# Loading the query and key weights first, filler products during the loads, three activation tables, the GroupNorm affine in VectorE steps, and a new order list

## The diff under test

- The load of the first weights is split: the query and key weights (512 KB) go first, then the tokens, the columns of vectors, the constants, and the value and output weights.
- TensorE issues 44 filler products of 128 x 128 bf16 ahead of its wait for the query and key weights. The bias product moves from the front into the first `out` step, and its addition on VectorE into the first `out_resid`.
- The choice of activation table was between two sets; it is now planned over the list with a third, `exp_and_others`, which holds the exponential and the tanh.
- ScalarE's step `gn_out` (two operations a group: times `gn_w`, plus `gn_b`) is gone. `gn_norm` on VectorE becomes two operations that multiply by `gn_w` too, and `gate` adds `gn_b` in place of its factor 0.5, which is put once into the output weights.
- The whole order list is new, with ten filler steps (61 products counted in `WARM`) where there were nine (62).

```diff
...
-WARM = [10, 13, 10, 3, 7, 2, 4, 11, 2]
+WARM = [7, 5, 13, 4, 5, 6, 2, 5, 11, 3]
...
 RUN = [(int(g), n) for n, g in (x.split(":") for x in (
-    "k0:0 q:0 mask:0 max0:0 s0_centre:0 k1:0 k0_out:0 q_out:0 k1_out:0 score0:0 v0:0 exp0:0 v1:0 probT0:0 score1:0 "
-    "score2:0 seed0:0 seed1:0 pnorm0:0 pv0:0 recip0:0 v0_out:0 v1_out:0 probT0_out:0 probT1:0 pv1:0 score3:0 max1:0 "
-    "exp1:0 pnorm1:0 pnorm2:0 probT2:0 recip1:0 pv0_out:0 probT1_out:0 max2:0 exp2:0 probT2_out:0 pv2:0 pv1_out:0 q:1 "
...
-    "scan5:7 spread3:7 seed6:7 spread4:7 spread5:7 read5:7 kv3:7 scan6:7 kv4:7 seed7:7 kv5:7 wkv2:7 warm2:7 kv6:7 "
-    "fk_sq:6 kv7:7 read6:7 scan7:7 read7:7 gn_sq:7 wkv3:7 warm3:7 add_y0:7 next_state:7 add_y1:7 spread6:7 ysq_sum:7 "
-    "gvar:7 warm4:7 spread7:7 gn_norm:7 gn_rstd:7 gn_out:7 gate:7 wo:7 warm5:7 x2:7 x2_sum:7 ln2_mean:7 warm6:7 "
-    "ln2_cent:7 sq2_sum:7 ln2_var:7 warm7:7 store:6 ln2_sq:7 ln2_rstd:7 ln2_norm:7 ln2_shift:7 fr:7 load_resid:7 fk:7 "
-    "warm8:7 ln2_out:7 fv:7 store:7 fk_sq:7 fr_tanh:7 x3:7"
+    "q:0 mask:0 k0:0 k1:0 q_out:0 score0:0 k0_out:0 v0:0 k1_out:0 exp0:0 v1:0 probT0:0 score1:0 score2:0 pv0:0 "
+    "pnorm0:0 max0:0 s0_centre:0 v0_out:0 recip0:0 v1_out:0 probT0_out:0 probT1:0 exp1:0 pnorm1:0 score3:0 pv1:0 "
+    "pnorm2:0 max1:0 probT2:0 pv2:0 seed0:0 q:1 probT1_out:0 recip1:0 pv0_out:0 exp2:0 probT2_out:0 max2:0 recip2:0 "
...
+    "scan5:7 read5:7 scan6:7 add_y0:7 seed7:7 gate_g:7 read6:7 scan7:7 spread2:7 kv3:7 rg_tanh:7 kv4:7 read7:7 fv:6 "
+    "warm3:6 kv5:7 kv6:7 kv7:7 x3:6 add_y1:7 gn_sq:7 wkv3:7 warm4:7 spread3:7 ysq_sum:7 spread4:7 spread5:7 spread6:7 "
+    "spread7:7 gvar:7 warm5:7 gn_norm:7 gn_rstd:7 gate:7 wo:7 warm6:7 load_resid:7 next_state:7 x2:7 x2_sum:7 "
+    "ln2_mean:7 warm7:7 store:6 ln2_cent:7 sq2_sum:7 ln2_var:7 warm8:7 ln2_sq:7 ln2_rstd:7 ln2_norm:7 ln2_shift:7 "
+    "store:7 fr:7 fk:7 warm9:7 fv:7 ln2_out:7 x3:7 fk_sq:7 fr_tanh:7"
...
         _free[_b] = max(KEY[_g, DRAINER[_u]], KEY[_g, _n])
+
+
+SETS = {"ln": ("natural_log_exp_and_others",), "exp": ("natural_log_exp_and_others", "exp_and_others"),
+        "tanh": ("exp_and_others", "gelu_apprx_tanh_and_others"), "gelu": ("gelu_apprx_tanh_and_others",)}
+NEEDS = {"inv_rms": "ln", "ln1_rstd": "ln", "gn_rstd": "ln", "ln2_rstd": "ln", "decay_exp": "exp", "maa1_tanh": "tanh",
+         "dec_tanh": "tanh", "rg_tanh": "tanh", "fr_tanh": "tanh",
+         **{f"exp{_i}": "exp" for _i in range(NCH)}, **{f"gelu{_i}": "gelu" for _i in range(4)}}
+
+
+LOADS, _first, _sets = {}, None, []
+for _g, _n in RUN:
+    if _n in NEEDS:
+        _both = [x for x in _sets if x in SETS[NEEDS[_n]]]
+        if not _both:
+            _first, _both = (_g, _n), SETS[NEEDS[_n]]
+        _sets = _both
+        LOADS[_first] = _sets[0]
...
+            a = W_AT["v"][0]
+            sp.dma_start(wt[:, 0:a], weights[:, 0:a]).then_inc(s["qk_loaded"], 16)
+            load_h(0)
             sp.dma_start(cols[:, :], vectors).then_inc(s["cols_loaded"], 16)
-            load_h(0)
-            sp.dma_start(wt[:, 0:W_CUT[1]], weights[:, 0:W_CUT[1]]).then_inc(s["w_loaded0"], 16)
             sp.dma_start(con[:, :], consts).then_inc(s["const_loaded"], 16)
+            sp.dma_start(wt[:, a:W_CUT[1]], weights[:, a:W_CUT[1]]).then_inc(s["w_loaded0"], 16)
             load_mask(0)
...
-            hold(pe, "cols_loaded", 16)
-            hold(pe, "w_loaded0", 16)
-            for c in range(DC):
-                mm = dense(banks[0][:, c:c + 1], w("o"), c, lambda kc: col("v_b", kc))
-            mm.then_inc(s["vb_full"], 1)
-            hold(pe, "outb_ready", 1)
+            hold(pe, "ones_ready", 1)
+            for _ in range(44):
+                nc.tensor.matmul(banks[7][:, 0:P], ones_bf[:, :], ones_bf[:, :], start=True, stop=True)
+            hold(pe, "qk_loaded", 16)
+
+            def value_bias(t):
+                hold(pe, "cols_loaded", 16)
+                hold(pe, "w_loaded0", 16)
+                for c in range(DC):
+                    mm = dense(t[:, c:c + 1], w("o"), c, lambda kc: col("v_b", kc))
+                mm.then_inc(s["vb_full"], 1)
...
                     hold(pe, "h_loaded", at("h_loaded", g, 16))
+                    hold(pe, "w_loaded0", 16)
                     for i in range(2 * half, 2 * half + 2):
...
             def out_mm(g):
+                if g == 0:
+                    free(pe, "out1", g)
+                    value_bias(tile("out1", g))
                 pe.wait_ge(s["attn_ready"], at("attn_ready", g, NCH))
...
                     free(pe, f"out{c}", g)
+                    if c == 1:
+                        hold(pe, "outb_ready", 1)
                     dense(tile(f"out{c}", g)[:, :], w("o"), c, lambda kc: attn[:, :, kc, :]).then_inc(s["out_full"], 1)
...
             def wo(g):
+                hold(pe, "ro_ready", 1)
                 pe.wait_ge(s["yg_ready"], at("yg_ready", g, 2))
...
             hold(act, "qb_ready", 1)
-            loaded = []
-
-            def table(name):
-                if loaded[-1:] != [name]:
-                    loaded.append(name)
-                    nc.scalar.preload_act_table_set(name)
-
+            def table(step, g):
+                if (g, step) in LOADS:
+                    nc.scalar.preload_act_table_set(LOADS[g, step])
...
-                    table("natural_log_exp_and_others")
+                    table(f"exp{ch}", g)
...
-                table("gelu_apprx_tanh_and_others")
+                table("maa1_tanh", g)
...
             def dec(g):
-                table("gelu_apprx_tanh_and_others")
+                table("dec_tanh", g)
                 act.wait_ge(s["dec_full"], at("dec_full", g, 1))
...
             def decay(g):
-                table("natural_log_exp_and_others")
+                table("decay_exp", g)
                 hold(act, "zeros_ready", 1)
...
             def gn_rstd(g):
-                table("natural_log_exp_and_others")
+                table("gn_rstd", g)
                 hold(act, "xn2_ready", at("xn2_ready", g - 1, 1))
...
-            def gn_out(g):
-                act.wait_ge(s["yn_ready"], at("yn_ready", g, 1))
-                for c in range(DC):
-                    nc.scalar.activation(y[:, c, :], y[:, c, :], ACT.Identity, scale=col("gn_w", c), bias=col("gn_b", c))\
-                        .then_inc(s["ya_ready"], 1)
-
             def ln2_sq(g):
...
             def ln2_rstd(g):
-                table("natural_log_exp_and_others")
-                hold(act, "yn_ready", at("yn_ready", g, 1))
+                table("ln2_rstd", g)
+                hold(act, "yn_ready", at("yn_ready", g, 2))
                 act.wait_ge(s["var2_full"], at("var2_full", g, 1))
...
                      "rk_out": k1_out, "rv_out": v1_out, "rr_out": r_out, "rg_tanh": rg, "ln1_sq": ln1_sq, "ln1_out": ln1_out,
-                     "gn_sq": gn_sq, "gn_out": gn_out, "ln2_sq": ln2_sq, "ln2_out": ln2_out, "fr_tanh": fr, "fk_sq": fk}
+                     "gn_sq": gn_sq, "ln2_sq": ln2_sq, "ln2_out": ln2_out, "fr_tanh": fr, "fk_sq": fk}
             for ch in range(NCH):
...
-            hold(dve, "vb_full", 1)
-            nc.vector.tensor_tensor(out_b[:, :], banks[0][:, 0:DC], cols[:, V_AT["out_b"]:V_AT["out_b"] + DC], ALU.add)\
-                .then_inc(s["outb_ready"], 1)
-
             def fold_mlp1():
...
                 f.then_inc(s["rv_ready"], 1)
+                nc.vector.tensor_scalar(w("ro"), w("ro"), 0.5, None, ALU.mult).then_inc(s["ro_ready"], 1)
...
                 if g == 0:
+                    hold(dve, "vb_full", 1)
+                    nc.vector.tensor_tensor(out_b[:, :], tile("out1", g)[:, 0:DC], cols[:, V_AT["out_b"]:V_AT["out_b"] + DC], ALU.add)\
+                        .then_inc(s["outb_ready"], 1)
                     fold_mlp1()
...
                 dve.wait_ge(s["x2_ready"], at("x2_ready", g, 2))
-                dve.wait_ge(s["yn_ready"], at("yn_ready", g, 1))
+                dve.wait_ge(s["yn_ready"], at("yn_ready", g, 2))
                 nc.vector.tensor_tensor(rstd_t[:, :], x[:, g % 3, 0, :], x[:, g % 3, 1, :], ALU.add).then_inc(s["x2sum_ready"], 1)
...
                 dve.wait_ge(s["y_ready"], at("y_ready", g, 2))
-                nc.vector.tensor_tensor(y[:, :, :], y[:, :, :], both(rstd_t[:, :]), ALU.mult).then_inc(s["yn_ready"], 1)
+                for c in range(DC):
+                    nc.vector.scalar_tensor_tensor(out=y[:, c, :], in0=y[:, c, :], scalar=col("gn_w", c), in1=rstd_t[:, :],
+                                                   op0=ALU.mult, op1=ALU.mult).then_inc(s["yn_ready"], 1)
...
                 for c in range(DC):
-                    dve.wait_ge(s["ya_ready"], at("ya_ready", g, c + 1))
-                    nc.vector.scalar_tensor_tensor(out=y[:, c, :], in0=y[:, c, :], scalar=0.5, in1=g_sb[:, c, :], op0=ALU.mult,
+                    dve.wait_ge(s["yn_ready"], at("yn_ready", g, c + 1))
```

(17 more changed lines are left out.)

## What the kernel has to compute

```python
q = latents @ q_w + q_b                      # 16 heads of 16
kv = concat([x, latents]) @ kv_w + kv_b
attn = softmax(where(mask, q k^T / DH, -inf)) @ v
attn_out = attn @ out_w + out_b + residual
x1 = gelu(rmsnorm(attn_out) @ mlp_w1 + b1) @ mlp_w2 + b2 + residual
# RWKV layer
xa = ln(x1); sx = shift(xa) - xa
t = tanh((xa + sx * maa_x) @ maa_w1); mw, mk, mv, mr, mg = t @ maa_w2
w = exp(-exp(time_decay + tanh(xw @ decay_w1) @ decay_w2))
r, k, v = xr @ Wr.T, xk @ Wk.T, xv @ Wv.T; g = silu(xg @ Wg.T)
out_l = r_l . (faaaa * k_l v_l + s);  s = k_l v_l + w_l * s      # 64 steps, 32 heads of 8
y = groupnorm(out) * gn_w + gn_b             # mean and variance over each head
x = x1 + (y * g) @ Wo.T
xc = ln(x); sxc = shift(xc) - xc
return x + sigmoid(xr2 @ fWr.T) * (square(relu(xk2 @ fWk.T)) @ fWv.T)
```

## Baseline

| what | before |
|---|---|
| median of 3 runs | 1102.54 us (1100.74 to 1103.86) |
| the profiled execution, its own time | 1099.41 us |
| its span | 1097.6 us |
| TensorE products busy | 978.9 us (89%), 5156 instructions |
| VectorE busy | 794.2 us (72%), 1062 instructions |
| ScalarE busy | 610.0 us (56%), 1677 instructions |
| GpSimd busy | 424.3 us (39%) |
| activation table loads (L790) | 60, 1283 ns each, 77.0 us |
| mean granted TensorE clock | 0.965 |

### One profiled run, no edit

One profiled execution on the slowest core, in us unless ns is written; L12 is line 12 of the kernel. 1 busy time (PEld: TensorE's weight loads), 2 busy tenths in 40 slices (PEclk: granted clock), 3 DMA queues, 4 the chain that ended last, 5 costly groups with the idle time before them and its releaser, 6 DMA issues. The chain is left out here.

```text
span 1097.6 us, 14793 instructions
## 1 busy us (share of the span) xinstructions
PE 978.9 (89%) x5156; PEld 497.4 (45%) x5156; DVE 794.2 (72%) x1062; ACT 610.0 (56%) x1677; POOL 424.3 (39%) x292
## 2 busy tenths in 40 slices
PE   6799799979998899979998799988999889979676
PEld 3545454445434544354444454444444553423443
DVE  1532549977896778866779769768797779978952
ACT  3854865397336874296634874467642985246022
POOL 0410473247232483227332373324631267216300
PEclk9999899999999999989998999989999989989899
DMA  8200144313451063322442035500741027307500
GB/s 300 72 1 1 49 56 64 57 47 46 55 77 49 1 96 50 50 68 37 59 84 65 1 40 64 108 14 1 107 69 19 2 31 115 51 0 96 76 2 19
DMA packets 28186, 60.39 MB, mean 55 GB/s; under 512 B 2928, under 2 KB 4048, under 8 KB 27728
## 3 DMA queue, kind: packets, MB, share of 16 engines
q1 hardware_dynamic: 28112, 59.45, 31.2%
HBM read 21.69 MB, written 4.19 MB: 24 GB/s over the span
## 5 line engine op out<-in xcount | busy, mean ns | idle before, releaser
L1370 POOL TENSOR_TENSOR st<-vb,k_sb 128x1008 f32<-128x1008 f32 x64 | 165.0, 2589 | 274.2 <-PE bank L714 202.3
L1338 POOL TENSOR_TENSOR work<-work,precip 128x512 f32<-128x512 f32 x128 | 133.0, 1066 | 286.1 <-DVE precip L1083 285.9
L824 ACT ACTIVATE work<-bank,nmax 128x128 f32<-128x128 f32 x512 | 179.5, 409 | 73.3 <-DVE nmax L1074 41.5
L1246 DVE TENSOR_TENSOR_SCAN st<-wsh,st 128x512 f32<-128x512 f32 x128 | 188.6, 1518 | 6.7 <-POOL st L1370 5.7
L824 ACT ACTIVATION_READ_ACCUMULATOR work<-bank,nmax 128x1 f32 x512 | 127.3, 249 | 0.0
L1348 POOL TENSOR_TENSOR ring<-ring,xa 128x512 f32<-128x512 f32 x80 | 100.8, 1291 | 53.4 <-DVE ring L1182 47.7
L487 PE MATMUL bank<-kT,wt 128*128 128x512 f32 x256 | 113.9, 596 | 1.6 <-DVE kT L1140 1.5
L487 PE MATMUL bank<-ring,wt 128*128 128x512 f32 x256 | 115.0, 597 | 0.1
L603 PE MATMUL bank<-work,wt 128*128 128x512 f32 x256 | 112.7, 595 | 0.0
L1074 DVE TENSOR_REDUCE nmax<-bank 128x4 f32<-128x512 f32 x128 | 79.3, 680 | 32.1 <-PE bank L543 32.0
L1257 DVE TENSOR_TENSOR st<-st,r_sb 128x1024 f32<-128x1024 f32 x64 | 95.5, 1503 | 0.5
(11 more groups left out here) (130 smaller groups left out, 1473.3 us busy)
## 6 DMA issues: line engine op xcount, KB each, us to landing
vb<-v_sb SPq DMA_DIRECT2D x128, 256.0 KB, 6.2
h<-in_tokens SPq DMA_DIRECT2D x8, 1024.0 KB, 5.6
x<-in_xres SPq DMA_DIRECT2D x8, 512.0 KB, 7.7
result<-xr SPq DMA_DIRECT2D x8, 512.0 KB, 7.2
wt<-in_weights SPq DMA_DIRECT2D x1, 2656.0 KB, 20.5
mask_i<-in_mask SPq DMA_DIRECT2D x8, 256.0 KB, 6.1
wt<-in_weights SPq DMA_DIRECT2D x1, 2048.0 KB, 14.8
wt<-in_weights SPq DMA_DIRECT2D x1, 1024.0 KB, 7.4
```

The costliest lines, as they stand in the source:

```text
L824: e = nc.scalar.activation(prob[:, r, i, :], tile(f"score{ch}{r}", g)[:, i * KEYS:(i + 1) * KEYS], ACT.Exp, bias=nmax[:, ch % 2, r, i:i + ...
L1246: scan = nc.vector.tensor_tensor_scan(part(g, n)[:, j, :], wsh[:, c, :, :].rearrange("p b t -> p (b t)"), part(g, n)[:, j, :], 0.0, ALU.mu ...
L1338: nc.gpsimd.tensor_tensor(prob[:, r, :, :], prob[:, r, :, :], precip[:, ch % 2, r, :].unsqueeze(2).broadcast_to([P, CB * DC, KEYS]), ALU.m ...
L1370: nc.gpsimd.tensor_tensor(part(g, n).rearrange("p j (b t) -> p j b t", b=GB)[:, :, :, 1:T], spread[:, :, :, 0:T - 1], k_of, ALU.mult).then ...
```

## On the chip

Change in run time: -1.3%.

| what | before | after |
|---|---|---|
| median of 3 runs | 1102.54 us | 1091.20 us (1090.57 to 1092.30) |
| ratio of after to before | | 0.9872, 95% interval 0.9834 to 0.9910 |
| the profiled execution, its own time | 1099.41 us | 1092.30 us |
| its span | 1097.6 us | 1090.5 us |
| TensorE products busy | 978.9 us | 982.3 us |

The two medians alone give 0.9897, which lies inside the interval of the ratio. The two traces differ by 7.1 us of span, less than the medians do, as the profiled execution of before was a quick one.

The account below looks back on a forecast made before the run. The prediction took TensorE to bound the kernel, with VectorE taking over near the end. Gains of 4 + 1.5 + 3 + 1 + 2 = 11.5 us from 1102.5 gave about 1091 us, between 1076 and 1103 us 8 times in 10.

Parts of the forecast that it names:

- TensorE bounds the kernel, and ScalarE does not: In the middle, TensorE is busy for 92 us of every 100, at a granted clock of 0.98, and ScalarE for 64.
- The start lies on the path: At the start, smaller first loads and the moved bias product gain about 4 us, fillers ahead about 1.5 us.
- The 1.5 us for the fillers: At the start, fillers keep TensorE at work, so the first 24 products, 11.95 us, come near 10.3 us: about 1.5 us.
- The freed ScalarE: In steady work, dropped GroupNorm operations and perhaps 15 table loads free some 30 us of ScalarE, counted as 3 us.
- The end of the last group: In the last group, removing the affine hop between the normalisation and the gate, which waited 0.95 us, gains about 1 us.
- The new list, 2 us: In the middle and at the end, the new order gains 2 us, as TensorE idles only 8 us of 100.

## Looking back

### Why the prediction was right

The forecast was 1091 us, and 1091.2 us were measured. It was right in its time, and that it came so close is luck: two terms of its sum were wrong in opposite directions.

What made the kernel faster is the new order list together with the removal of ScalarE's GroupNorm step, in the steady groups in the middle. Five groups' worth of work, 3056 products of TensorE, took 628.5 us before and 616.8 us after, and 47.7 and 38.1 us of this were without a product. With everything but the new list the same work took 632.2 us, 47.1 us of them without a product, and the ratio was 0.9969 where the whole change has 0.9872. With everything but the start-up part the work took 616.7 us, 38.1 us without a product, and the ratio was 0.9901. With everything but the removal of the GroupNorm step 42.4 us were without a product, and the ratio was 0.9923. The granted TensorE clock rose with it: its mean was 0.962 to 0.964 in the kernel before on three chips, 0.963 with everything but the new list, 0.969 to 0.970 in the changed kernel without its start-up part or without its third table, and 0.966 in the three runs of the changed kernel itself. The clock that was not granted (one less the mean clock, times the time) puts 3 to 8 us of the gain on this, an estimate.

- TensorE bounds the kernel, and ScalarE does not: right. With the third activation table left out, ScalarE has 12 more loads of 1283 ns, and the ratio is 0.9865, as good as the whole change.
- "The start lies on the path", 5.5 us: the sizes came out in the profiled execution, and the step failed. The real work begins 4.5 us earlier there (forecast 4), and the first 24 products take 1.4 us less (forecast 1.5). But of the 5.9 us at the first scores 1.7 us were left at the first attention output. VectorE, in its fixed order, waited 3.90 us for the state's transfer with the first softmax's reciprocals behind it. With that state step moved behind the reciprocals, the first attention output came 4.4 us earlier. In the whole change, taking the start-up part out costs about 3 us. On the kernel before, the start-up part alone measured 0.9997, and there the lead went another way: behind the first attention output the same 922 products took 165.0 instead of 160.8 us, at a granted clock of 0.94 instead of 0.97, and over all runs the clock was 0.960 against 0.964. The forecast followed TensorE's stream only, and did not ask what else the other engines' next steps wait for, nor whether the clock would stay. The 1.5 us for the fillers were in part luck too: in three of the six traces with fillers the 24 products took 10.54 us, in the other three 12.23 us, where the kernel before took 11.95 us.
- The freed ScalarE, 3 us: near in sum, wrong in the split. The tables brought nothing. Putting the GroupNorm step back on ScalarE costs about 0.5%, 3.5 to 5.6 us. It counts as a link between two VectorE steps rather than as ScalarE's time: TensorE's wait for the gate, the VectorE step behind it, was 13.7 us before, 13.2 us with the step put back, and 6.5 us in the changed kernel, while 15.4 us of ScalarE's time in table loads cost nothing.
- The end of the last group, 1 us: right. From the start of `gn_norm` to the output product it was 3.55 us before (1056.68 to 1060.23 us) and is 2.79 us now (1050.29 to 1053.08 us), 0.8 us less.
- The new list, 2 us: this term failed most. Between the kernel with all parts but the list and the whole change lie 1.0% and 9.4 us of span (1099.9 against 1090.5 us): 5.4 us of TensorE without a product and 4.0 us of products that ran faster, at a mean clock of 0.966 against 0.962. The argument was that TensorE idles only 8 us of 100, so that little could be taken. In the five groups the idle time fell by a fifth, from 47.7 to 38.1 us, and the sum had no term for the clock, which was granted more. And the gain was forecast "there and at the end", but behind those five groups, up to the last output product, the idle time grew from 27.9 to 31.5 us.

The parts do not add. The list alone, with the GroupNorm step at a good place, measured 0.9953; the other parts alone 0.9969; both together 0.9872, more than the 0.9922 that the product of the two gives, by about as much as the intervals allow. TensorE's idle time in the five groups says the same: 47.7 us before, 47.1 us with the other parts alone, 40.8 us with the list alone, 38.1 us with both. One reason is shown, the order of VectorE's steps: in seven of the eight groups the old list had other work of VectorE between `gn_norm` and `gate`, in three of them the LayerNorm's normalising step, time that the ScalarE step needed anyway. With the ScalarE step gone and the old list kept, that work still stood there, and TensorE still waited 14.0 us for the gate. Only the new list puts the gate next in most groups, and only without the ScalarE step can it run at once.

Left open: which moves in the list cut the wait for the normalised probabilities from 13.3 to 7.4 us (with the old list and all other parts it is 14.9 us), and why the start-up part alone lowers the granted clock. The removal of the GroupNorm step by itself under the old list was not run, nor was a list in which only one engine takes the new order.

### What to carry to other kernels

An order list and the dependences that it was planned for belong together: removing a hop between engines brings little until the steps that filled its gap are moved (here a wait of 13.7 us was still 14.0 us), and a list planned without a hop lost 0.7% by one step at the wrong place in four groups. Before a head start is counted, follow each in-order engine to its next wait, since a transfer that is not earlier can take the lead back. Where the bounding engine is idle for 8% in many short waits, price a new order by all of them, not by the longest, and look at the granted clock beside the waits: by the estimate from the mean clocks, 3 to 8 us of the gain came by it. A window of the same products in two traces is compared by the engine's time without a product first, as the products' own time moves with the clock from one execution to the next.

### What the runs showed of the hardware

A change of ScalarE's table cost the load alone. ScalarE's timeline of the kernel after, near the end:

```profile
1080.12 1.14 ACT L1023 ACTIVATE xr<-xr 128x512 f32<-128x512 f32 x2
1081.27 1.28 ACT L817 ACT_TABLE_LOAD   x1
...
1082.57 1.09 ACT L1014 ACTIVATE sq_t<-bank 128x512 f32<-128x512 f32 x2
```

The operation before ends at 1081.26 us, and the one behind starts 0.02 us after the load's end at 1082.55 us. All 48 later loads of this trace begin within 0.02 us of the operation before them, and behind 24 of them the next one starts within 0.1 us. The Trainium skill (ScalarE: Activation LUTs, "What ACT_TABLE_LOAD costs") puts a switch at 1283 ns for the load and about 1380 ns for a drain. The trace agrees on the load; no drain of that length is seen on either side of it, and the measurement decides.

In the kernel before, the first real products run at half their later pace. TensorE did nothing until 9.46 us, and its weight loads, one for each product, come 0.86 us apart from 12.57 to 14.28 us and 0.43 us apart from 14.76 us on:

```profile
13.42 0.33 PEld L487 LDWEIGHTS bank<-h,wt 128*128 128x128 f32 x1 [0.52 <-issue]
14.28 0.24 PEld L487 LDWEIGHTS bank<-h,wt 128*128 128x128 f32 x1 [0.52 <-issue]
14.76 0.19 PEld L487 LDWEIGHTS bank<-h,wt 128*128 128x128 f32 x1 [0.24 <-issue]
```

The granted clock that the profile prints for this stretch is 1.00 all the same, so at the start of a trace the spacing says more than the printed clock. In the kernel after, the fillers end at 5.93 us, the real work begins 1.09 us later, and all 24 products are 0.43 to 0.44 us apart.

The fillers did not always hold the clock. In six traces with fillers TensorE waited 1.05 to 1.20 us behind them three times, and the 24 products took 10.54 us. In the other three it waited 1.91, 2.37 and 2.69 us, and they took 12.23 us, as in the kernel with the start-up part alone, where the granted clock is 0.50 from 7.60 to 11.00 us:

```profile
7.60:11.00 3.40, 3.40 (x6) 1.32 (x5) 0.74 (x4) 0.60 (x1) 0.00 (x0) 0.50 0.76 243
```

In the four traces without fillers they took 11.95 to 13.16 us. The fillers were not run apart from the earlier loads.
